# First graph-convolution pass: the product with W2 as two plain float32 matmuls per tile instead of six matmuls of split operands

### What is the reference?

```python
def reference(x, src, dst, ...):
    edge_index = jnp.stack([src, dst])                       # 50000 edges, sorted by dst
    x = x + gnn(_layernorm(x), W1, b1, W2, b2, edge_index)   # x: 50000 x 256, W1, W2: 256 x 256
    return x + ffn(_layernorm(x)[None], ...)[0]              # slice attention

def gnn(x, W1, b1, W2, b2, edge_index):
    ...                                                      # self loops, degrees, norm
    def gcn_conv(h, W, b):
        m = (h @ W)[src] * norm[:, None]
        return jax.ops.segment_sum(m, dst, num_segments=n) + b
    x1 = gcn_conv(x, W1, b1)
    x1 = x1 / jnp.maximum(jnp.linalg.norm(x1, axis=-1, keepdims=True), 1e-12)
    x2 = gcn_conv(x1, W2, b2)
    return x2 + x
```

### Which lines change?

In `first_conv` ScalarE copies the transposed tile to `cent_t` as float32, and TensorE multiplies it by `w` as it was loaded, in two float32 matmuls per tile. `w_hi`, `w_lo`, `hi`, `lo`, `rest_of` and their semaphores go. `turn` now waits for ScalarE's copy where it waited for VectorE's rest. The other stages stay as they are.

```diff
@@ -592,12 +592,11 @@
         sem = lambda n: new_semaphore(f"{n}_{tag}")
         ps = lambda n, s: ctx.enter_context(nc.psum_tensor(f"{n}_{tag}", s, F32))
         w = sb("w", [P, KD, D])
-        w_hi, w_lo = sb("w_hi", [P, KD, D], F32R), sb("w_lo", [P, KD, D], F32R)
         own = sb("own", [P, RING, SLOTS, D])
         base = sb("base", [P, RING, SLOTS, D])
         cent = sb("cent", [P, 2, SLOTS, D])
         squares = sb("squares", [P, SLOTS, D])
-        hi, lo = sb("hi", [P, 4, 2, KD, P], F32R), sb("lo", [P, 4, 2, KD, P], F32R)
+        cent_t = sb("cent_t", [P, 4, 2, KD, P])
         out = sb("out", [P, RING, SLOTS, D])
         var, root, safe, inverse = (sb(n, [P, 2, SLOTS]) for n in ("var", "root", "safe", "inverse"))
         factor, twice = sb("factor", [P, RING, SLOTS]), sb("twice", [P, RING, SLOTS])
@@ -612,7 +611,7 @@
             src_ok, placed, hot_ok, agg_ok = sem("src_ok"), sem("placed"), sem("hot_ok"), sem("agg_ok")
         else:
             sums = sb("sums", [P, RING, SLOTS, D])
-        w_in, w_split = sem("w_in"), sem("w_split")
+        w_in = sem("w_in")
         own_in = [sem(f"own_in{b}_") for b in range(RING)]
         x_in = [sem(f"x_in{b}_") for b in range(RING)]
         stored = [sem(f"stored{b}_") for b in range(RING)]
@@ -620,8 +619,8 @@
         own_ok, cent_ok, squared, rooted, made_safe, inverted, factor_ok, twice_ok = (
             sem(n) for n in ("own_ok", "cent_ok", "squared", "rooted", "made_safe", "inverted", "factor_ok",
                              "twice_ok"))
-        turned_ok, hi_ok, lo_ok, product_ok, out_ok, scaled_ok, base_ok, z2_ok = (
-            sem(n) for n in ("turned_ok", "hi_ok", "lo_ok", "product_ok", "out_ok", "scaled_ok", "base_ok", "z2_ok"))
+        turned_ok, cent_t_ok, product_ok, out_ok, scaled_ok, base_ok, z2_ok = (
+            sem(n) for n in ("turned_ok", "cent_t_ok", "product_ok", "out_ok", "scaled_ok", "base_ok", "z2_ok"))
         block = ctx.enter_context(nc.Block())
 
         place = lambda b, h: (2 * b + h) % 4
@@ -664,12 +663,6 @@
 
         @block.vector
         def _(dve):
-            dve.wait_ge(w_in, 16)
-            dve.tensor_copy(w_hi[:, :, :], w[:, :, :]).then_inc(w_split, 1)
-            dve.wait_ge(w_split, 1)
-            dve.tensor_tensor(w_lo[:, :, :], w[:, :, :], w_hi[:, :, :].bitcast(F32), ALU.subtract
-                              ).then_inc(w_split, 1)
-
             def sources(it, b):
 
                 for j in range(SLOTS):
@@ -685,14 +678,6 @@
                     hot[:, b * SLOTS + j, :, :], m.columns[:, None, :].to_broadcast([P, WINDOW, P]),
                     m.window[:, bass.ds(t, 1), :].rearrange("p a w -> p (a w)")[:, :, None].to_broadcast([P, WINDOW, P]),
                     ALU.is_equal).then_inc(hot_ok, 1)
-
-            def rest_of(it, b, h):
-
-                u, k = 2 * (RING * it + b) + h, place(b, h)
-                dve.wait_ge(hi_ok, u + 1)
-                wait(dve, product_ok, u - 3)
-                dve.tensor_tensor(lo[:, k, :, :, :], turned[:, h, :, :, :], hi[:, k, :, :, :].bitcast(F32),
-                                  ALU.subtract).then_inc(lo_ok, 1)
 
             def own_part(it, b):
 
@@ -748,17 +733,14 @@
                         mark(*at, j)
 
             def group(it, b):
-                later, far, beyond, marked = (shifted_group(m, it, b, by) for by in range(1, 5))
+                far, beyond, marked = (shifted_group(m, it, b, by) for by in range(2, 5))
                 coming = shifted_group(m, it, b, RING + 2)
-                rest_of(it, b, 1)
                 marks(marked, 0)
                 lengths(it, b)
                 if not (isinstance(it, int) and it == 0 and b == 0):
                     second_base(*group_before(it, b), 1)
                 if far is not None:
                     first_result(*far, 0)
-                if later is not None:
-                    rest_of(*later, 0)
                 marks(marked, 1)
                 if near and coming is not None:
                     sources(*coming)
@@ -785,7 +767,6 @@
                     first_result(0, b, h)
                     marks((0, 2 + b), h)
             own_part(0, 2)
-            rest_of(0, 0, 0)
             loop(dve, m, group)
             second_base(m.iters - 1, m.last - 1, 1)
 
@@ -849,7 +830,7 @@
                 u, k = 2 * (RING * it + b) + h, place(b, h)
                 act.wait_ge(turned_ok, u + 1)
                 wait(act, product_ok, u - 3)
-                act.activation(hi[:, k, :, :, :], turned[:, h, :, :, :], ACT.Copy).then_inc(hi_ok, 1)
+                act.activation(cent_t[:, k, :, :, :], turned[:, h, :, :, :], ACT.Copy).then_inc(cent_t_ok, 1)
 
             def scale_product(it, b, h):
                 g = RING * it + b
@@ -888,7 +869,7 @@
 
         @block.tensor
         def _(pe):
-            pe.wait_ge(w_split, 2)
+            pe.wait_ge(w_in, 16)
 
             def slots_of(it, b):
                 return pe.value_load(m.first_slots[0:1, bass.ds(RING * it + b, 1)], min_val=0,
@@ -914,7 +895,7 @@
             def turn(it, b, h):
                 u = 2 * (RING * it + b) + h
                 pe.wait_ge(cent_ok, 2 * u + 2)
-                wait(pe, lo_ok, u - 1)
+                wait(pe, cent_t_ok, u - 1)
                 for i in range(2):
                     for c in range(KD):
                         done = pe.transpose(turned[:, h, i, c, :],
@@ -924,17 +905,12 @@
             def multiply(it, b, h):
 
                 u, k = 2 * (RING * it + b) + h, place(b, h)
-                pe.wait_ge(hi_ok, u + 1)
+                pe.wait_ge(cent_t_ok, u + 1)
                 wait(pe, z2_ok, 2 * (u - 3))
                 for i in range(2):
                     for c in range(KD):
-                        pe.matmul(product[:, k, i, :], hi[:, k, i, c, :], w_hi[:, c, :], start=c == 0, stop=False)
-                        pe.matmul(product[:, k, i, :], hi[:, k, i, c, :], w_lo[:, c, :], start=False, stop=False)
-                    if i == 0:
-                        pe.wait_ge(lo_ok, u + 1)
-                    for c in range(KD):
-                        done = pe.matmul(product[:, k, i, :], lo[:, k, i, c, :], w_hi[:, c, :],
-                                         start=False, stop=c == KD - 1)
+                        done = pe.matmul(product[:, k, i, :], cent_t[:, k, i, c, :], w[:, c, :],
+                                         start=c == 0, stop=c == KD - 1)
                 done.then_inc(product_ok, 1)
 
             def group(it, b):
```

### What did one profiled run look like?

One profiled execution on the slowest core, in us unless ns is written; L12 is line 12 of the kernel. 1 busy time (PEld: TensorE's weight loads), 2 busy tenths in 40 slices (PEclk: granted clock), 3 DMA queues, 4 the chain that ended last, 5 costly groups with the idle time before them and its releaser, 6 DMA issues. The chain is left out here.

```text
span 4157.9 us, 106957 instructions
## 1 busy us (share of the span) xinstructions
PE 3801.5 (91%) x22502; PEld 3084.9 (74%) x22503; DVE 3561.8 (86%) x10009; ACT 2232.6 (54%) x7648; POOL 2517.8 (61%) x3432
## 2 busy tenths in 40 slices
PE   6599977888888888699999999999999969999999
PEld 2399966777777777566666666666666649999999
DVE  9899968999999999799999999999999945555555
ACT  0177744555555555566666666666666623333333
POOL 8577746676767667476666666666666613333333
PEclk9799988999999999899999999999999969999999
DMA  0188866777777777444444444444444437878886
GB/s 20 49 262 262 263 188 192 240 240 233 240 234 240 238 239 240 169 157 159 168 153 157 170 155 165 161 155 166 161 154 165 143 119 280 282 281 279 279 280 234
DMA packets 436675, 828.54 MB, mean 199 GB/s; under 512 B 32131, under 2 KB 335491, under 8 KB 411396
## 3 DMA queue, kind: packets, MB, share of 16 engines
q1 hardware_dynamic: 398852, 723.88, 51.4%
q0 software_dynamic: 37632, 102.81, 8.2%
HBM read 465.85 MB, written 360.71 MB: 199 GB/s over the span
## 5 line engine op out<-in xcount | busy, mean ns | idle before, releaser
L1553 PE MATMUL tokens_n<-weights_n,y 128*128 128x512 f32 x1564 | 735.4, 593 | 0.0
L909 PE MATMUL agg_n<-got_n,hot_n 128*128 x2352 | 561.9, 389 | 171.8 <-DVE cent_n L716 146.5
L909 PEld LDWEIGHTS agg_n<-got_n,hot_n 128*128 128x128 f32 x2352 | 433.6, 191 | 261.1 <-issue 208.9
L1807 POOL TENSOR_TENSOR o_base<-o_x,b_out 128x256 f32<-128x256 f32 x392 | 276.7, 735 | 496.6 <-DVE o_out L1822 448.5
L1335 POOL TENSOR_TENSOR weights_n<-expd_n,inv_total_n 128x512 f32<-128x512 f32 x392 | 456.5, 1165 | 117.1 <-DVE inv_total_n L1430 117.1
L1798 ACT ACTIVATE o_hi<-o_turned 128x512 fp32r<-128x512 f32 x392 | 234.1, 597 | 522.6 <-PE o_turned L1786 522.6
L808 POOL TENSOR_TENSOR base_n<-base_n,b 128x256 f32<-128x256 f32 x392 | 336.3, 859 | 273.9 <-ACT base_n L845 269.9
L1828 DVE TENSOR_TENSOR o_lo<-o_turned,o_hi 128x512 fp32r<-128x512 f32 x392 | 271.5, 693 | 266.1 <-ACT o_hi L1798 266.1
L1517 PE MATMUL agg_n<-got_hi_n,hot_n 128*128 x1176 | 454.7, 416 | 30.9 <-DVE got_n L1412 30.9
L801 POOL DMA_INDIRECT got_n<-messages,src_now_n x392 | 413.3, 1054 | 103.8 <-issue 46.9
L1296 ACT ACTIVATE expd_n<-logits_n,neg_top_n 128x64 f32<-128x64 f32 x1568 | 463.6, 307 | 0.0
(11 more groups left out here) (203 smaller groups left out, 11354.4 us busy)
## 6 DMA issues: line engine op xcount, KB each, us to landing
slice_weights<-weights_n SPq DMA_DIRECT2D x98, 1024.0 KB, 4.0
o_weights<-slice_weights SPq DMA_DIRECT2D x98, 1024.0 KB, 6.0
t_rows<-in_x SPq DMA_DIRECT2D x98, 512.0 KB, 4.4
messages<-t_out SPq DMA_DIRECT2D x98, 512.0 KB, 3.2
own_n<-messages SPq DMA_DIRECT2D x98, 512.0 KB, 5.3
base_n<-in_x SPq DMA_DIRECT2D x98, 512.0 KB, 5.6
messages<-out_n SPq DMA_DIRECT2D x98, 512.0 KB, 5.3
z<-base_n SPq DMA_DIRECT2D x98, 512.0 KB
```

The source lines that it names most:

```text
L909: done = pe.matmul(agg[:, j, :], hot[:, b * SLOTS + j, n, :], got[:, bass.ds(k, 1), :].rearrange("p a d -> p (a d)"), start=n == 0, stop=n ...
L1553: done = pe.matmul(tokens[c][:, :], m.y[0:rows, b % 2, j, c * P:(c + 1) * P], weights[0:rows, b, j, :], start=at == 0, stop=at == last_tile)
L1807: pool.tensor_tensor(base[:, b % 2, j, :], x1[:, b, j, :], m.b_out[:, :], ALU.add).then_inc(base_ok, 1)
```

### How long did it take before?

| | before |
|---|---|
| time, median of 3 runs | 4151.59 us (4146.16 to 4158.5) |
| the profiled execution: its own time | 4159.53 us |
| its span in the profile | 4157.9 us |
| TensorE matmul (PE) busy | 3801.5 us, 91% |
| TensorE weight load (PEld) busy | 3084.9 us, 74% |
| VectorE (DVE) busy | 3561.8 us, 86% |
| ScalarE (ACT) busy | 2232.6 us, 54% |
| GpSimd (POOL) busy | 2517.8 us, 61% |
| moved by DMA | 828.54 MB, mean 199 GB/s |

### What was predicted before the run?

VectorE paced the first convolution; after the change it and TensorE would share nearly one floor (4.84 and 4.83 us per half). Taking 5.08 us: 0.44 x 196 = 86 us, 4151.6 - 86 = 4066 us, range 4025 to 4112 us.

### Did it help?

New time over old: 0.962, so faster.

| | before | after |
|---|---|---|
| time, median | 4152.74 us (4146.16 to 4158.5) | 3996.62 us (3993.01 to 3999.43) |
| ratio to before | | 0.962, 95% interval 0.9608 to 0.9632 |
| span of the profiled execution | 4157.9 us | 3997.8 us |

Windows of the kernel after, with the columns of the earlier trace rows; the first of the two windows answers to the row there.

What follows compares the result with a forecast made beforehand.

Steps and rivals of the forecast that it cites:

- VectorE set the pace of the first pass: First convolution: VectorE busy 194.26 of 200 us, TensorE 171.28; removing the rest takes 0.675 us per half off the path.
- TensorE becomes the limit: First convolution: the new product's 8 float32 records take 1.79 us, raising TensorE's floor from 4.55 to 4.83 us per half.
- Two equally loaded engines that wait for each other in turn won't reach it: First convolution: the shared floor, a gain of 0.68 us per half or 133 us, is missed; 5.08 us per half likeliest.
- VectorE's floor of 4.84 us: First convolution: VectorE's time per half without the rest, 5.52 - 0.68 = 4.84 us, with ScalarE's copy unchanged.
- their share of 0.75: First convolution: DMA engines, at a share of 0.75, must carry the same bytes in less time, another reason against the floor.
- The other side, 4207 us from a product that lies open in every half: First convolution: sums, cent, next sums chain both engines; 0.28 x 196 = 55 us added, 4207 us; slower given 0.04.

### Why was the prediction wrong: TensorE reached its floor, and nothing was lost to coupling?

The forecast was 4066 us, with a range of 4025 to 4112; 3996.62 us were measured. In the first pass, the one of the first convolution, the work goes by halves of a group (two tiles of 128 rows), 196 of them. The prediction took 5.52 us per half before, floors of 4.84 us for VectorE and 4.83 us for TensorE after, and 5.08 us as the likeliest. Measured: 4.76 us.

- **VectorE set the pace of the first pass: right.** It was 97% busy, and the prediction put the removed operation, the rest of the split (0.675 us per half), on the path. With the rest taken away and the old six matmuls kept, the kernel took 3983.75 us, 0.9578 of before. With an operation of the same size, on data nobody waits for, put back into the changed kernel, it took 4158.74 us, 0.9999 of before. **The main cause of the measured gain is this VectorE time**: 139.6 of the 160.1 us between the two profiled spans lie in the first pass, whose half went from 5.52 to 4.76 us. That TensorE's transposes no longer wait for VectorE isn't the cause, since that freedom was still there in the run with the operation put back.
- **TensorE becomes the limit: right, its size slightly off.** The prediction gave it 4.83 us per half: 20 float32 records of 0.224 us, read from a sequence that began behind a wait, and 0.35 us for the transposes. After the change the records follow every 0.216 us, and the transposes take 0.44 us where the plain product comes behind them (0.35 before the old product, in a stretch without a wait too), which makes 4.76 us. The 0.07 us are worth 14 us over 196 halves. That TensorE is the limit is shown by the run with the rest gone and the old, shorter product: its first pass was 21.1 us faster still (944.8 against 965.9 us) with the same VectorE work.
- **The step that failed: "Two equally loaded engines that wait for each other in turn won't reach it".** The prediction took 5.08 us per half instead of the floor of 4.84, which is 47 us over 196 halves. It is the largest term of the miss: without it the same sum gives 4018 us, which already lies below the stated range. TensorE worked 797.57 of 800 us and waited 1.4 us for VectorE. The engines weren't equally loaded either. VectorE's floor of 4.84 us was too high, since with the rest gone and the shorter product a half took 4.68 us, and its 768 us of busy time held waits that give way. With a small operation more per half, booked at 0.45 us, the first pass took only 8.4 us longer, and the one-hot marks shrank from 825 to 642 ns each. The marks (VectorE's operations that build the one-hot matrices) and the own parts (those that scale the node's own rows) read two SBUF operands and vary: a mark took 818 ns in the median in one kernel, 545 in another. Operations with one operand in PSUM stay at 470 to 477 ns. The Trainium skill, "SBUF — State Buffer", section "Who interferes with whom", says that a VectorE instruction with two SBUF inputs contends with a GpSimd instruction that reads SBUF. The trace of the changed kernel agrees, instruction by instruction, from 700 to 1500 us: the 77 marks beside which no addition of the GpSimd ran took 542 to 554 ns, the 258 others 908 ns in the mean; for the own parts it is 472 ns (128 of them) against 687 ns (208), and for `cent`, which reads one operand from PSUM, 473 against 470 ns. No run took the GpSimd's additions away.
- **The DMA engines weren't a brake.** The prediction held back some of the gain for their share of 0.75. It rose to 0.87, from 238 to 274 GB/s in the steady stretch, with no loss of pace to be seen, and to 281 GB/s in the run without the rest.
- **Two terms were missing from the sum.** The first pass starts 4.9 us earlier, about 4.1 of them since VectorE no longer waits for W2 and splits it. And the pass of the second convolution, untouched, was 16.6 us faster: before, VectorE stood about 2.8 us at the head of each loop iteration, with instruction loads going on (156 packets against 50). Moving only its program, by 39 semaphore increments that nobody waits for, brought stalls and packets back (58.2 us in 21 waits, 158 packets) and cost 44.2 us. So these 16.6 us belong to the place of the code, not to the float32 product. Kernels whose code lay at the same place lost about the same (16.6 and 16.7 us; 23.9 and 26.1 us); why the same 2.8 us cost so different sums from place to place stays open.
- **The sum again:** 86 forecast, 47 for the coupling that didn't come, 14 for TensorE's size, 4.9 for the start, 16.6 for the second pass: 168.5 us, against 160.1 between the spans. The rest lies in the first pass: 196 x 0.76 = 149 us, and 139.6 were measured. Beyond 196 halves at the steady pace the pass took about 24 us before and 33 us after; what takes the 9 us more stays open.
- **The other side, 4207 us from a product that lies open in every half: refuted.** The plain product with the rest kept took 4149.89 us, 0.9983 of before (0.9974 to 0.9993), since the longer product fell into TensorE's wait for VectorE, which shrank from 116.6 to 67.3 us in 800.

### What carries over to other kernels?

Price a shift of work between two engines by the new work of each per repetition, and take TensorE's work from the starts of records in a gapless stretch; where buffers let one engine run ahead, the slower one's floor can be had almost in full, as here, and a discount for coupling needs a row that shows it. A busy share isn't a load: look whether the same operation has different durations (min, median, max) in the kernel before. Its shortest gives the engine's lower bound; how much of the rest gives way is told only by a run. Compare the untouched stages too, and look at the head of their loops for waits on "issue" beside the count of instruction packets: a change of program length can move time there that has nothing to do with what was changed.

### What did the runs show of the hardware that had not been expected?

- VectorE's operations with two SBUF operands take longer beside an addition of the GpSimd, and all of it is booked as busy: in the changed kernel a mark of 128x384 float32 took 542 to 554 ns without one beside it and 908 ns in the mean with one. Beside the GpSimd's gathers alone (69 marks) it stayed at 542 to 554 ns.
- The place of a loop in an engine's program can cost time. VectorE's loop of the second pass has 377 instructions of 64 bytes, 24 KB, in the compiled program's file, where its places are counted, branch labels included; no trace holds them. It ends at instruction 1838 in the kernel before and in the run with the rest kept, at 1822 in the moved one, and at 1811 in the two with an added load: all five have the 2.8 us stall per iteration. It ends at 1783 after the change and 1785 with the rest gone, and these two have none (4.2 and 4.0 us in 21 waits). The Trainium skill, "Runtime: NRT & Kernel Launch", section "Instruction fetch mechanics", gives most engines 32 KiB of instruction memory, refilled in 16 KiB blocks of 256 instructions, with a fetch for a taken branch whose target isn't in the two blocks held. If blocks are counted from the program's start with the labels in them, which no run here shows, a boundary lies at 1792, between the two sets, and the loops that cross it touch three blocks. The runs agree with that; the trace's packets are of about 8 KB (1.28 MB in 156).
- One plain float32 matmul of 128x256 runs as two records, 0.216 us apart (8 in 1.73 us), and a float32r matmul of that size takes about 0.12 us. Two plain ones per tile cost 0.86 us of TensorE, the six of before 0.75 us (1.51 us per two tiles): the threefold split was 0.11 us per tile cheaper on TensorE in the product and cost VectorE 0.34 us per tile.
